# An attention block whose loop branches are announced at the head of the loop's body

## The chip, the cores and the metric

The kernel runs on one core of one Trainium2 chip. The metric is device time in microseconds (us), lower is better. Engines are TensorE (PE in the profile, its weight loads PEld), VectorE (DVE), ScalarE (ACT), GpSimd (POOL) and SyncE (SP).
## The reference

The input x is a batch of 16 images of 512 channels and 32 x 32 pixels, so 1024 tokens of 512 channels. All is float32.

```python
xt = x.reshape(B, C, N).transpose(0, 2, 1)                  # 16 x 1024 x 512
qkv = (xt @ W_qkv + b_qkv).reshape(B, N, 8, 3 * 64)
q, k, v = jnp.split(qkv, 3, axis=-1)
attn = jax.nn.softmax(jnp.einsum('bihd,bjhd->bhij', q, k) * 64 ** -0.5, axis=-1)
res = jnp.einsum('bhij,bjhd->bihd', attn, v).reshape(B, N, 512)
x = (res @ W_out + b_out + xt).transpose(0, 2, 1).reshape(B, C, H, W)
# second layer: a gate from the mean over pixels, added to every pixel
y = relu6(w_guide @ mean(x)); y = w_fuse @ y
y = relu6((y - bn_mean) * rsqrt(bn_var + 1e-5) * bn_gamma + bn_beta)
return x + y[:, :, None, None]
```

## The kernel before

Every engine has one hand-written program (one function per engine in the block), and the engines meet through counting semaphores alone. A float32 product is made of float32r terms: each operand is split into a high and a low part, and two or three matmuls are summed in PSUM.

A batch element is 8 heads of 16 units, so 128 units (UNITS is 16, STEPS is 128). In one unit TensorE makes a 128x512 tile of transposed scores (function scores, lines 1211 and 1212), ScalarE takes the exponential of it twice (lines 767 and 781: the part rounded to float32r, p_hi, and the full one, p_raw), GpSimd or VectorE takes the difference p_lo (lines 581 and 975), VectorE sums p_raw over the keys for the denominator (line 983), and TensorE multiplies p_hi and p_lo by the values three units later (LAG is 3; lines 1225 and 1230). Beside the units lies the side work, each at a fixed place of a hand-written table: projections of the next heads (qk, line 1149), row maxima for the softmax (line 1181 on TensorE, 928 on VectorE), shifts, denominators, the output projection (line 1128). SyncE copies the pieces of q and k between partitions.

Between two batch elements stands a seam: the value projection of the next element (line 1168) mixed with the last work of this one.

What repeats for every batch element is a loop of 15 rounds. It is not cut at the seam but in the middle of an element: each engine first works off units 0 to 63 of element 0, then enters the loop, whose body is units 64 to 127 of element b, the seam, and units 0 to 63 of element b + 1 (FIRST is 64). After the loop come units 64 to 127 of element 15 and the tail. So the branch back stands, on every engine on its own, between unit 63 and unit 64 of elements 1 to 14. It is taken 14 times; the fifteenth time the program falls through. There is no barrier at it, and no semaphore is reset. The five loops stand at lines 544 (SyncE), 632 (GpSimd), 853 (ScalarE), 1084 (VectorE) and 1345 (TensorE); the record of a branch carries the line of its loop. The first instructions of the body are register work of the counts that waits compare with.

In TensorE's function scores unit g waits for p_raw of unit g - 2 (two PSUM banks of scores); in ScalarE's attention a unit that is the first of a half head (as unit 64) writes its second exponential to ps_t and waits until VectorE has read the sum of the unit before from there (line 983); in VectorE's attention the sum of unit g - 1 is the first work of unit g.

Of the kernel before, what the change touches and what calls it, by code (L numbers as in the profile page):

```python
# [13 lines left out]
BATCH, C, TOK = 16, 512, 1024  # L14
# [191 lines left out]
def attention_block_kernel(nc, x, w_qkv, b_qkv, w_out, b_out, w_guide, w_fuse, gamma, beta, mean, var, out):  # L206
# [4 lines left out]
    with ExitStack() as ctx:  # L211
# [205 lines left out]
        def _(sp):  # L417
# [70 lines left out]
            def attention(b, first, end, prev):  # L488
                for g in range(first, end):
                    h, u = divmod(g, UNITS)  # L490
                    if u == COPY1_AT:
                        copy_q(b, h, 1)
                    if u == COPY0_AT and h + 1 < HEADS:
                        copy_q(b, h + 1, 0)
                    for item in beside(h, u):
                        if item[0] == "shift":
                            shift_operand(b, item[1], item[2])
                        if whole(item):
                            spread_high(b, item[1], item[2])
                            spread_low(b, item[1], item[2])  # L500
                    for of, half in due(DEN, h, u):
                        spread_den(b, of, half)
                    for of, half in due(RCP, h, u):
                        spread_rcp(b, of, half)
                    if prev and (h, u) == GATE_W_AT:
                        load_gate_w(b)
                    if not prev and (h, u) == GATE_KEPT_AT:
                        keep_gate_w()

            def seam(b):  # L510
                for item in SEAM:
                    if item[0] == "qk":
                        spread_high(b + 1, 0, item[1])
                        spread_low(b + 1, 0, item[1])
                        if item[1] == 0:
                            copy_q(b + 1, 0, 0)
                    if item[0] == "den":
                        spread_den(b, HEADS - 1, 1)
                    if item == ("v", 4, 1):
                        spread_rcp(b, HEADS - 1, 1)  # L520
                    if item[0] == "shift":
                        shift_operand(b + 1, 0, 0)
                    if item[0] == "qk early":
                        spread_high(b + 1, 1, 0)
                        spread_low(b + 1, 1, 0)
# [15 lines left out]
            spread_high(0, 1, 0)  # L541
            spread_low(0, 1, 0)
            attention(0, 0, FIRST, False)
            with sp.Fori(0, BATCH - 1) as b:
                attention(b, FIRST, STEPS, True)
                seam(b)
                attention(b + 1, 0, FIRST, True)
# [6 lines left out]
        def _(pool):  # L554
# [52 lines left out]
            def attention(b, first, end):  # L607
                for g in range(first, end):
                    h, u = divmod(g, UNITS)
                    if u % KT:  # L610
                        p_low(b, g)
                    for of, half in due(SUM_SPLIT, h, u):
                        split_sum(b, of, half)
                    for of, half in due(NORM, h, u):
                        normalise(b, of, half, (p_lo_done, n_add(b, add_of(g))))
                    for of, half in due(RES, h, u):
                        if of % 2:
                            split_res(b, of // 2, half)

            def end(b, has_next):  # L620
                split_sum(b, HEADS - 1, 1)
                normalise(b, HEADS - 1, 0, (sum_lo_done, n_head_half(b, 2 * HEADS - 1)))
                for j in range(X_BESIDE, 2 * CK) if has_next else []:
                    split_x(b + 1, j)
                split_res(b, PAIRS - 1, 0)
                normalise(b, HEADS - 1, 1, (res_lo_done, n_pair_half(b, 2 * PAIRS - 2)))
                split_res(b, PAIRS - 1, 1)
# [1 line left out]
            for k in range(CK):  # L629
                split_first_x(k)  # L630
            attention(0, 0, FIRST)
            with pool.Fori(0, BATCH - 1) as b:
                attention(b, FIRST, STEPS)
                end(b, True)
                attention(b + 1, 0, FIRST)
# [5 lines left out]
        def _(act):  # L641
# [174 lines left out]
            def seam(b, nb, prev):  # L816
                for item in SEAM:
                    if not prev and item in REST_AT:
                        split_rest(REST_AT.index(item))
                    if item[0] == "qk":  # L820
                        qk(nb, 0, item[1])
                    if item[0] == "v" and item[2] == V_PARTS - 1:
                        v(nb, item[1])
                    if item[0] == "shift":
                        shift(nb, 0, 0)
                    if item[0] == "qk early":
                        qk(nb, 1, 0)
                    if prev and item == ("pv", STEPS - 1):
                        bottom(b, HEADS - 1, 1, True)
                        load_x_seam(nb)  # L830
                    if prev and item == ("v", 1, 0):
                        split_sum(b, HEADS - 1, 1, True)
                    if prev and item in SEAM_X:
                        split_x(nb, X_BESIDE + SEAM_X.index(item))
                    if prev and item[0] == "den":
                        split_res(b, PAIRS - 1, 0)
                        den(b, HEADS - 1, 1, True)
                    if prev and item == ("v", 7, 0):
                        split_res(b, PAIRS - 1, 1)
# [10 lines left out]
            nc.scalar.activation(ident[:, :], ident_raw, ACT.Copy).then_inc(ident_done, 1)  # L850
            seam(0, 0, False)
            attention(0, 0, FIRST, False, True)
            with act.Fori(0, BATCH - 1) as b:
                attention(b, FIRST, STEPS, True, True)
                seam(b, b + 1, True)
                attention(b + 1, 0, FIRST, True, True)
# [14 lines left out]
        def _(dve):  # L871
# [114 lines left out]
            def attention(b, first, end, prev, has_next):  # L986

                chunk = 0
                for g in range(first, end):
                    h, u = divmod(g, UNITS)  # L990
                    if g:
                        use_p(b, g - 1)
                    for half, at in enumerate(QK_LOW):
                        for item in beside(*divmod(g - at, UNITS)) if g >= at else []:
                            if whole(item) and item[2] == half:
                                qk_lower(b, item[1], half)
                    for item in beside(h, u):
                        if item[0] == "max":
                            row_max(b, item[1], item[2])
                    for of, half in due(JOIN, h, u):  # L1000
                        join(b, of, half, prev)
                    for item in beside(*divmod(g - 1, UNITS)) if g else []:
                        if item[0] == "out":
                            out_add(b, *item[1:4], side_bank(item))
                    if has_next and g and (g - 1) % UNITS in X_AT.get((g - 1) // UNITS, ()):
                        split_x(b + 1, chunk)
                        chunk += 1
                    for item in tail(h, u) if prev else []:
                        tail_item(b - 1, item)
                    if not prev and (h, u) in SET_UP_AT:  # L1010
                        set_up(SET_UP_AT[h, u])
                    for of, half in due(RCP, h, u):
                        reciprocal(b, of, half)
                if end == STEPS:
                    use_p(b, STEPS - 1)
# [65 lines left out]

            seam(0, 0, False)
            attention(0, 0, FIRST, False, True)
            with dve.Fori(0, BATCH - 1) as b:
                attention(b, FIRST, STEPS, True, True)
                seam(b, b + 1, True)
                attention(b + 1, 0, FIRST, True, True)
# [9 lines left out]
        def _(pe):  # L1097
# [238 lines left out]
            def steady(b):  # L1336

                for item in SIDE_LAST.values():
                    left(item, *evacuated(b, item))
# [2 lines left out]
            pe.wait_ge(vec_loaded, 16 * 8)  # L1342
            seam(0, 0, False)
            attention(0, 0, FIRST, False, True)
            with pe.Fori(0, BATCH - 1) as b:
                steady(b)
                attention(b, FIRST, STEPS, True, True)
                seam(b, b + 1, True)
                attention(b + 1, 0, FIRST, True, True)
# [45 lines left out]
```

## Time and profile before

| what | value |
|---|---|
| time before, median of 3 runs | 4437.0 us (4431.46 to 4441.01) |
| the profiled execution's own time | 4429.48 us |
| its span, first to last instruction | 4427.7 us |
| granted TensorE clock, mean | 0.981 of full speed |
| TensorE matmuls busy | 4145.1 us (94%) |
| VectorE busy | 3515.9 us (79%) |
| ScalarE busy | 3158.4 us (71%) |
| GpSimd busy | 3164.0 us (71%) |

### The profile page before, as it was taken

To read this page: it belongs to the slowest core of one execution; us is meant where nothing else is said; L and a number is where in the kernel's file an instruction comes from. 1 tells how busy PE (TensorE), PEld (TensorE's weight loads), DVE (VectorE), ACT (ScalarE), POOL (GpSimd) and SP (SyncE) were. 2 spreads that over 40 slices of the span, in tenths; PEclk is the share of its full clock that TensorE was granted. 3 is DMA by queue.
4 is the path that set the end of the run, shared out by engine and by line. 5 is a ranking of instruction groups with operands and counts; after the bars stand their busy time and mean duration, and the time that the engine had idled before them with its cause. 6 is when DMAs were issued, how large, how long until landed. Compare 5 with 4: busy or idle time off the path is not lost.

```text
span 4427.7 us, 79717 instructions
## 1 busy us (share of the span) xinstructions
PE 4145.1 (94%) x17448; PEld 3209.7 (72%) x17448; DVE 3515.9 (79%) x6100; ACT 3158.4 (71%) x5897; POOL 3164.0 (71%) x2504
## 2 busy tenths in 40 slices
PE   7999999999999999999999999999999998999997
PEld 5777776777767777777777777777777776777775
DVE  5878878789787887878878788787888877788786
ACT  4767767678676786767867677676777767777676
POOL 3867867678676785767867678676786767768676
PEclk9999999999999999999999999999999999999998
DMA  3223223232232322323223232222323223232231
GB/s 97 77 63 89 61 56 90 64 90 59 61 89 59 93 60 65 85 68 90 59 74 76 61 94 63 79 68 63 88 62 88 66 61 85 62 93 61 58 90 49
DMA packets 243790, 322.81 MB, mean 73 GB/s; under 512 B 107952, under 2 KB 109488, under 8 KB 243248
## 3 DMA queue, kind: packets, MB, share of 16 engines
q1 hardware_dynamic: 203312, 218.24, 21.1%
q10 hardware_dynamic: 39936, 98.60, 6.8%
q14 instruction: 355, 2.91, 0.3%
q8 instruction: 187, 3.06, 0.3%
HBM read 113.26 MB, written 34.60 MB: 33 GB/s over the span
## 4 chain that ended last, share of the span: by engine, by line
PE 62%; DMA 15%; issue 7%; DVE 6%; ACT 3%; SPq 2%; POOL 2%; ACTq 0%; DVEq 0%; POOLq 0%
PE ps_p L1149 11%; PE ps_p L1181 9%; PE ps_s L1211 7%; PE ps_s L1212 7%; PE ps_o L1225 7%; PE ps_o L1230 7%; DMA k_twice<-q_both 6%; PE ps_p L1128 6%; PE ps_s L1168 6%; DMA q_both<-qk_low 3%; DMA den_sp<-side 3%; DMA rcp_dram<-rcp_sp 2%; DVE top_half L928 1%; DVE ps_t L983 1%; ACT p_raw L781 1%
## 5 line engine op out<-in xcount | busy, mean ns | idle before, releaser
L581 POOL TENSOR_TENSOR p_lo<-p_raw,p_hi 128x512 fp32r<-128x512 f32 x1792 | 2286.8, 1291 | 710.8 <-ACT p_raw L781 684.0
L928 DVE TENSOR_REDUCE top_half<-ps_p 128x1 f32<-128x512 f32 x2048 | 1398.9, 686 | 411.0 <-PE ps_p L1181 405.8
L767 ACT ACTIVATE p_hi<-ps_s 128x512 fp32r<-128x512 f32 x2048 | 1222.6, 597 | 587.0 <-PE ps_s L1212 536.1
L983 DVE TENSOR_TENSOR ps_t<-ps_t,p_raw 128x512 f32<-128x512 f32 x1536 | 1061.8, 691 | 92.6 <-ACT p_raw L781 87.9
L781 ACT ACTIVATE p_raw<-ps_s 128x512 f32<-128x512 f32 x1792 | 1071.5, 598 | 3.9 <-DVE ps_t L983 3.9
L1181 PE MATMUL ps_p<-k_twice,q_both 128*128 128x512 f32 x2048 | 838.4, 413 | 167.5 <-DMA q_both<-qk_low 106.9
L1211 PE MATMUL ps_s<-q_both,k_twice 128*128 128x512 f32 x2048 | 825.8, 403 | 55.8 <-issue 21.6
L1230 PE MATMUL ps_o<-p_lo,vv 128*128 128x512 f32 x2048 | 815.8, 398 | 2.2 <-POOL p_lo L581 2.2
L1225 PE MATMUL ps_o<-p_hi,vv 128*128 128x512 f32 x2048 | 817.7, 399 | 0.0
L1212 PE MATMUL ps_s<-q_shift,k_low 65*128 65x512 f32 x2048 | 815.7, 398 | 0.0
L1181 PEld LDWEIGHTS ps_p<-k_twice,q_both 128*128 128x128 f32 x2048 | 388.4, 190 | 387.3 <-issue 138.3
L1211 PEld LDWEIGHTS ps_s<-q_both,k_twice 128*128 128x128 f32 x2048 | 389.0, 190 | 179.4 <-issue 43.7
L596 POOL TENSOR_TENSOR res<-res,side 64x512 f32<-64x512 f32 x256 | 328.8, 1284 | 217.3 <-DMA side<-rcp_dram 201.0
L587 POOL TENSOR_TENSOR sum_lo<-p_sum,sum_hi 128x512 fp32r<-128x512 f32 x256 | 330.0, 1289 | 205.2 <-ACT sum_hi L729 200.9
L1230 PEld LDWEIGHTS ps_o<-p_lo,vv 128*128 128x128 f32 x2048 | 392.4, 192 | 103.7 <-POOL p_lo L581 15.1
L1225 PEld LDWEIGHTS ps_o<-p_hi,vv 128*128 128x128 f32 x2048 | 392.6, 192 | 87.7
L1212 PEld LDWEIGHTS ps_s<-q_shift,k_low 65*128 65x128 f32 x2048 | 388.9, 190 | 76.2
L1149 PE MATMUL ps_p<-x_hi,wqkv_hi 128*128 128x512 f32 x1024 | 409.9, 400 | 26.5 <-DVE wqkv_lo L888 26.4
L1149 PE MATMUL ps_p<-x_lo,wqkv_hi 128*128 128x512 f32 x1024 | 411.1, 401 | 0.0
L1149 PE MATMUL ps_p<-x_hi,wqkv_lo 128*128 128x512 f32 x1024 | 407.4, 398 | 0.0
L915 DVE SCALAR_TENSOR_TENSOR qk_low<-ps_p,b_qk,q_both 128x512 fp32r<-128x512 f32 x256 | 191.9, 750 | 142.8 <-ACT q_both L707 141.7
L707 ACT ACTIVATE q_both<-ps_p,b_qk 128x512 fp32r<-128x512 f32 x256 | 176.9, 691 | 159.3 <-PE ps_p L1149 156.3
(109 smaller groups left out, 5340.2 us busy)
## 6 DMA issues: line engine op xcount, KB each, us to landing
k_twice<-q_both SPq DMA_DIRECT2D x512, 128.0 KB, 2.6
k_low<-qk_low SPq DMA_DIRECT2D x256, 128.0 KB, 2.6
q_both<-qk_low SPq DMA_DIRECT2D x256, 128.0 KB, 2.2
q_shift<-q_both SPq DMA_DIRECT2D x256, 128.0 KB
side<-rcp_dram SPq DMA_DIRECT2D x256, 128.0 KB, 3.5
acc<-in_x_dram ACTq DMA_DIRECT2D x64, 512.0 KB, 5.8
out_dram<-acc ACTq DMA_DIRECT2D x64, 512.0 KB, 2.9
gate_w<-in_x_dram ACTq DMA_DIRECT2D x75, 256.0 KB, 2.7
```

The lines of the kernel that those rows point to most:

```text
L581: nc.gpsimd.tensor_tensor(out=p_lo[:, g % LO_BUFS, :], in0=p_raw[:, g % RAW_BUFS, :], in1=p_hi[:, g % HI_BUFS, :].bitcast(F32), op=ALU.sub ...
L587: nc.gpsimd.tensor_tensor(out=sum_lo[:, :], in0=p_sum[:, :], in1=sum_hi[:, :].bitcast(F32), op=ALU.subtract).then_inc(sum_lo_done, 1)
L767: nc.scalar.activation(p_hi[:, g % HI_BUFS, :], ps_s[:, g % SCORE_BANKS, :], ACT.Exp, scale=SCALE).then_inc(p_hi_done, 1)
L781: nc.scalar.activation(raw, ps_s[:, g % SCORE_BANKS, :], ACT.Exp, scale=SCALE).then_inc(p_raw_done, 1)
L928: nc.vector.tensor_reduce(out=top_half[:, 4 * half + block, kh:kh + 1], in_=side_bank(("max", h, i)), op=ALU.max, axis=AX_X).then_inc(max_ ...
L983: nc.vector.tensor_tensor(out=p_sum[:, :] if kt == KT - 1 else ps_t[:, :], in0=ps_t[:, :], in1=p_raw[:, g % RAW_BUFS, :], op=ALU.add).then ...
L1149: done = mm(side_bank(("qk", h, half)), *terms[i], start=(i == 0), stop=(i == len(terms) - 1))
L1181: mm(side_bank(("max", h, i)), q_both[:, h % 2, first:first + P], k_twice[:, h % 2, half_cols[kh]], start=True, stop=True).then_inc(max_ps, 1)
L1211: mm(to, k_twice[:, h % 2, keys], q_both[:, h % 2, half_cols[half]], start=True, stop=False)
L1212: mm(to, k_low[0:DK + 1, h % 2, keys], q_shift[0:DK + 1, half, :], start=False, stop=True).then_inc(score_ps, 1)
L1225: mm(to, vv[:, kt, h, :], p_hi[:, g % HI_BUFS, :], start=(kt == 0), stop=False)
L1230: mm(to, vv[:, kt, h, :], p_lo[:, g % LO_BUFS, :], start=False, stop=(kt == KT - 1)).then_inc(pv_ps, 1)
```

## The change

```diff
-            with sp.Fori(0, BATCH - 1) as b:
+            with nc.Fori(0, BATCH - 1, engines=[mybir.EngineType.SP], hint_back_edge=True) as b:
...
-            with pool.Fori(0, BATCH - 1) as b:
+            with nc.Fori(0, BATCH - 1, engines=[mybir.EngineType.Pool], hint_back_edge=True) as b:
...
-            with act.Fori(0, BATCH - 1) as b:
+            with nc.Fori(0, BATCH - 1, engines=[mybir.EngineType.Activation], hint_back_edge=True) as b:
...
-            with dve.Fori(0, BATCH - 1) as b:
+            with nc.Fori(0, BATCH - 1, engines=[mybir.EngineType.DVE], hint_back_edge=True) as b:
...
-            with pe.Fori(0, BATCH - 1) as b:
+            with nc.Fori(0, BATCH - 1, engines=[mybir.EngineType.PE], hint_back_edge=True) as b:
```

## Rows read from the trace of the kernel before

**Rows 1.** The page: busy time, the chain that ended last, and the instruction queues.
```profile
PE 4145.1 (94%) x17448; PEld 3209.7 (72%) x17448; DVE 3515.9 (79%) x6100; ACT 3158.4 (71%) x5897; POOL 3164.0 (71%) x2504
...
q14 instruction: 355, 2.91, 0.3%
q8 instruction: 187, 3.06, 0.3%
...
PE 62%; DMA 15%; issue 7%; DVE 6%; ACT 3%; SPq 2%; POOL 2%; ACTq 0%; DVEq 0%; POOLq 0%
```

**Rows 2.** Waits, whole span: who waited <- for whom: us, times, longest.
```profile
DVE p_sum L983 <- issue: 47.7, 14, 3.9
...
PE ps_s L1211 <- issue: 21.6, 14, 1.9
```

**Rows 3.** TensorE's loop line, whole span: ns min/median/max, first and last start.
```profile
L1345 PEldq COMPARE_BRANCH  x15: 79/3547/3963, 456.5 to 4279.9; - x15
```

**Rows 4.** The five loop lines, 450 to 470 us: branch, and first instruction behind it.
```profile
L1345 PEldq COMPARE_BRANCH  x1: 3732/3732/3732, 456.5 to 456.5; - x1
L1345 PEldq FUSED_REGOPS  x1: 50/50/50, 460.3 to 460.3; - x1
...
L1084 DVEq COMPARE_BRANCH  x1: 63/63/63, 458.1 to 458.1; - x1
L1084 DVEq FUSED_REGOPS  x1: 62/62/62, 462.2 to 462.2; - x1
...
L853 ACTq COMPARE_BRANCH  x1: 63/63/63, 459.0 to 459.0; - x1
L853 ACTq FUSED_REGOPS  x1: 50/50/50, 462.1 to 462.1; - x1
...
L632 POOLq COMPARE_BRANCH  x1: 45/45/45, 458.6 to 458.6; - x1
L632 POOLq FUSED_REGOPS  x1: 50/50/50, 462.2 to 462.2; - x1
...
L544 SPq COMPARE_BRANCH  x1: 54/54/54, 465.5 to 465.5; - x1
L544 SPq FUSED_REGOPS  x1: 60/60/60, 465.8 to 465.8; - x1
```

**Rows 5.** Windows, unit 60's start to unit 76's: busy us (count), clock, DMA.
```profile
178.05:206.36 28.31, 28.31 (x123) 22.30 (x122) 25.94 (x45) 22.80 (x43) 24.08 (x20) 1.00 0.24 57
452.10:482.82 30.72, 28.81 (x123) 22.12 (x122) 25.75 (x45) 22.96 (x43) 24.04 (x20) 1.00 0.24 54
4000.34:4030.90 30.56, 28.96 (x123) 22.11 (x122) 25.76 (x45) 22.96 (x43) 24.01 (x20) 1.00 0.25 56
4275.48:4304.13 28.65, 28.46 (x123) 22.19 (x122) 26.09 (x45) 22.80 (x43) 24.11 (x20) 1.00 0.25 57
```

**Rows 6.** Timeline around the first branch back: start, us, instruction, idle before.
```profile
456.62 0.40 PE L1211 MATMUL ps_s<-q_both,k_twice 128*128 128x512 f32 x1
...
460.51 0.50 PE L1211 MATMUL ps_s<-q_both,k_twice 128*128 128x512 f32 x1 [1.67 <-issue]
...
464.24 0.40 PE L1211 MATMUL ps_s<-q_both,k_twice 128*128 128x512 f32 x1
...
459.60 0.59 ACT L739 ACTIVATE side<-ps_o 64x512 f32<-64x512 f32 x1
...
463.22 0.58 ACT L781 ACTIVATE ps_t<-ps_s 128x512 f32<-128x512 f32 x1 [0.32 <-DVE p_sum L983]
...
458.21 0.68 DVE L928 TENSOR_REDUCE top_half<-ps_p 128x1 f32<-128x512 f32 x1
462.49 0.69 DVE L983 TENSOR_TENSOR p_sum<-ps_t,p_raw 128x512 f32<-128x512 f32 x1 [3.60 <-issue]
```

**Rows 7.** Timeline, units 63 and 64 of element 15, where the branch isn't taken.
```profile
4279.99 0.39 PE L1211 MATMUL ps_s<-q_both,k_twice 128*128 128x512 f32 x1
...
4282.10 0.40 PE L1211 MATMUL ps_s<-q_both,k_twice 128*128 128x512 f32 x1
```

## Prediction before the run

> **What bounds the kernel now.** I read the page first. TensorE's matmuls are busy 94% of the span and hold 62% of the chain that ended last; the next engine, VectorE, is busy 79% [rows 1]. So the kernel lives on TensorE never pausing, and anything that makes it pause 14 times counts 14 times. The change touches only the loop's branch, so the second view is the waits, and there the share of the chain called "issue" (7%, which has many causes) is to be searched for a part that repeats with the loop. It is there: VectorE waited 14 times for nothing that the profile shows ahead of line 983, 47.7 us in all, and TensorE 14 times ahead of line 1211, 21.6 us in all [rows 2]. Fourteen is the number of times that the branch is taken, and a unit's scores and the sum of the unit before are the first work of TensorE and of VectorE in the body.
>
> The third view is the loop's own line. On TensorE the branch instruction lasted 79 ns at the least, 3547 ns in the median and 3963 ns at the most, 15 records in all [rows 3]. The last, which falls through, started at 4279.9. On the other engines the branch's record is short and the time lies behind it. In the first of the 14 the branch stood at 456.5 on TensorE and lasted 3.73 us, so the body went on at 460.3. VectorE: branch at 458.1, next instruction at 462.2, 4.1 us. GpSimd: 458.6 to 462.2, 3.6 us. ScalarE: 459.0 to 462.1, 3.1 us. SyncE alone: 465.5 to 465.8, 0.3 us [rows 4]. Four engines stand still for 3 to 4 us after a taken branch, with no wait for data. The fifth doesn't, so a taken branch as such costs 0.3 us. What is missing on the four must be the code: the program comes in over queues of its own, 187 pieces of 16.4 KB (3.06 MB) and 355 of 8.2 KB (2.91 MB) [rows 1], so an engine holds only a piece of a long body.
>
> **What a branch back costs in the end.** Not 4 us, since the engines hold queued work and run side by side. Two stretches with the same work and no taken branch show the cost: the same sixteen units in element 0 (before the loop is entered) and in element 15 (the loop falls through). From the start of unit 60 to the start of unit 76 they take 28.31 and 28.65 us, mean 28.48. Elements 1 to 14 take 30.72 us in the first case and 30.56 in the last, with the same 123 matmul records and the same 45, 43 and 20 instructions on VectorE, ScalarE and GpSimd [rows 5]; the mean of all fourteen is 30.72, the least 30.25 and the most 31.99. So one taken branch costs 30.72 - 28.48 = 2.24 us, and fourteen cost 31.3 us. TensorE's own part can be read off: unit 63's scores to unit 64's took 3.89 us (456.62 to 460.51), with the pipe empty for 1.67 us; in element 15 the same step took 2.11 us (4279.99 to 4282.10) [rows 6, 7]. No transfer or engine of this kernel runs on a clock of its own: every wait is for other work of the loop, so once all engines are earlier they stay earlier, and I expect no give-back.
>
> **The change part by part.** It removes nothing from the program. If the hint brings the branch's target in beforehand:
>
> The stall on TensorE goes from 3.5 us to about SyncE's 0.3 us [rows 3, 4]. This lies under work: its branch starts at 456.5, and matmuls already queued run until 458.84 (460.51 less the idle 1.67) [rows 6], 2.3 us later. VectorE's branch stands 0.8 us ahead of the end of the work in its pipe (458.21 + 0.68), ScalarE's 1.2 us ahead (459.60 + 0.59) [rows 4, 6]. So 0.3 us is covered on all of these, and the whole 2.24 us goes. Both ends: 2.24 us if all is covered, 1.94 if 0.3 us stays visible. I take 2.24.
>
> The added instruction: no record of before shows one of its kind. The nearest rows are sequencer register work of 50 to 63 ns and SyncE's 0.3 us from branch to next instruction [rows 4]. Bounds: 0 and 0.3 us for each of 15 rounds, 0 to 4.5 us. It stands at the head of the body where TensorE has some 2 us of queued matmuls, so I take 0; if that cover were gone (a round that enters with an empty queue) it would cost its own length. On SyncE, which already goes on within 0.3 us, it can only add; SyncE runs behind the others' results (its branch is 9 us behind TensorE's), so up to 0.1 to 0.3 us might delay a copy. Nothing for the sum.
>
> The extra transfers of code: at the most one piece per engine and round, 15 x 4 pieces on queues that together hold 0.6% of the engines' time [rows 1]. Nothing.
>
> When the stall goes, what is late next? Behind it comes the ordinary state of element 15: matmul on matmul, and 28.65 us for the sixteen units [rows 5]. No other wait is within 2 us there.
>
> [...]
>
> Sum against the profiled execution: its own time is 4429.48 us, span 4427.7. 4429.5 - 14 x 2.24 = 4429.5 - 31.3 = 4398.2 us. That execution was 7.5 us faster than the median of the three runs, 4437.0. What is timed will be a median, so I move the sum there: 4437.0 - 31.3 = 4405.7, rounded 4406 us, 0.7% faster.
>
> **The rivals.**
>
> Rival 1, the hint isn't heeded: the engine reads code only in sequence and the target is fetched after the branch as now. For it: the stall is nearly the same in all fourteen cases (30.25 to 31.99 us for the stretch), and the program has been fetched in plain pieces. Against it: nothing in the trace. Time: 4437 plus 0 to 4.5 us of added instructions, so 4437 to 4441.
>
> Rival 2, only some engines profit. The misses lie side by side, and both sides have to go. If VectorE, ScalarE and GpSimd are served but TensorE isn't, TensorE's 3.89 - 2.11 = 1.78 us per branch stay (the step's time without a branch taken off) [rows 6, 7] and 2.24 - 1.78 = 0.46 us goes: 6.4 us, 4431. If TensorE is served and VectorE isn't, nothing is won: unit 66's scores need unit 64's second exponential, which waits for VectorE's sum (462.49) and runs at 463.22 for 0.58 us, and unit 66 stands at 464.24 already [rows 6]. So 4431 to 4437. The same would happen if the target's piece is there but the next one comes late because the body's head lies near a piece's end.
>
> Rival 3, slower. The hint stands at the very start of the body, a whole round (some 273 us: fourteen rounds from 456.5 to 4279.9 [rows 3]) before the branch. If the engine fetches the named piece at once, it displaces the piece that runs or the next in sequence, which must come again, and at the branch the target has long been displaced. The branch then costs what it does now, and each round pays one more miss near the body's head, of the same kind and in the same units. Its price is the measured 2.24 us: 15 x 2.24 = 33.6 us, 4471. It decides from the point at which fetching is tied to reading the hint and not to coming near the branch. For it: the branch of SyncE, with a short body, is already served, so the store does keep what is near. Against it: code arrives at 0.6% of the transfer time, so a single piece fetched in excess should be repaired while queued work runs; half the price or nothing is likelier than all of it.
>
> **How the numbers follow.** A difference of 0.2% (9 us) is about what a measurement of this kernel can tell from none. Chances: forecast 0.76, rival 2 0.10, rival 1 0.08, rival 3 0.06. The forecast's own range is 4399 to 4413: the cost per branch of 1.94 to 2.24 us gives 4406 to 4410, and the three runs before lay from 4431.46 to 4441.01, some 5 us to either side. To leave no more than 2 in 10 out the range takes in rival 2 as far as 4433. Faster by over 0.2%: the forecast and a part of rival 2 where the served engines win more, 0.79. Same: 0.15, the rest of rival 2, rival 1 and a mild rival 3. Slower: 0.06.
>
> **What would show it.** In the profile after, TensorE's branch record should last 0.1 to 0.4 us in all 15 cases instead of 3.5; the gap from branch to next instruction should be under 0.5 us on VectorE, ScalarE and GpSimd; both 14-fold "issue" waits should be gone; units 60 to 76 should take 28.3 to 28.9 us in all elements. If the branch is quick but these units still take 30.7 us, the miss has moved to the next piece of code. If branches last 3.5 us still, the hint isn't heeded. If units right behind the head of the body lose time that elements 0 and 15 don't, rival 3 holds. The forecast fails too if the branch costs go but the rounds (now some 273 us each) don't become 2.2 us shorter, because another wait took the place.

## The result and the profile after

The changed kernel takes 4405.87 us in the median of 7 runs (4401.15 to 4425.4). Before, measured with it, takes 4436.93 us (4426.64 to 4441.01). The two medians lie 31 us apart, as forecast (4406 us). The ratio, which weighs all runs, is 0.9945 with a 95% interval of 0.9924 to 0.9967: 24 us faster, between 15 and 34. The profiled execution took 4405.87 us, with a span of 4404.1 us.

The page after, busy times and the queues that bring the code (against [rows 1]):

```profile
PE 4146.4 (94%) x17448; PEld 3216.9 (73%) x17448; DVE 3519.5 (80%) x6100; ACT 3156.1 (72%) x5897; POOL 3165.6 (72%) x2504
...
q14 instruction: 316, 2.59, 0.3%
q8 instruction: 174, 2.85, 0.3%
```

No engine does less work. But fewer pieces of code are fetched: 174 instead of 187 of the large ones and 316 instead of 355 of the small ones, 13 and 3 x 13 fewer, about one for each taken branch and served engine.

TensorE's loop line over the whole span (columns as in [rows 3]), and the loop lines at the first branch back, 450 to 470 us (against [rows 4]):

```profile
L1345 PEldq BRANCH_PREFETCH_HINT  x15: 36/36/45, 183.2 to 3982.7; - x15
...
L1345 PEldq COMPARE_BRANCH  x15: 88/357/404, 456.7 to 4252.9; - x15
```
```profile
L1345 PEldq COMPARE_BRANCH  x1: 404/404/404, 456.7 to 456.7; - x1
L1345 PEldq BRANCH_PREFETCH_HINT  x1: 36/36/36, 457.2 to 457.2; - x1
...
L1084 DVEq COMPARE_BRANCH  x1: 90/90/90, 458.3 to 458.3; - x1
L1084 DVEq BRANCH_PREFETCH_HINT  x1: 39/39/39, 458.9 to 458.9; - x1
...
L853 ACTq COMPARE_BRANCH  x1: 81/81/81, 459.3 to 459.3; - x1
L853 ACTq BRANCH_PREFETCH_HINT  x1: 36/36/36, 459.8 to 459.8; - x1
...
L632 POOLq COMPARE_BRANCH  x1: 63/63/63, 458.8 to 458.8; - x1
L632 POOLq BRANCH_PREFETCH_HINT  x1: 31/31/31, 459.3 to 459.3; - x1
```

The branch's median on TensorE fell from 3547 to 357 ns. From branch to next instruction VectorE needs 0.54 us in the mean of fourteen (3.92 before), ScalarE 0.43 (2.86), GpSimd 0.42 (3.38). The hint costs 36 ns on TensorE.

The windows from unit 60's start to unit 76's, elements 1, 14 and 15 (against [rows 5]):

```profile
452.33:480.63 28.30, 28.30 (x123) 22.27 (x122) 26.23 (x45) 22.79 (x43) 24.09 (x20) 1.00 0.26 58
3977.82:4006.12 28.30, 28.30 (x124) 22.31 (x122) 26.23 (x45) 22.82 (x43) 24.07 (x20) 1.00 0.26 59
4248.47:4277.40 28.93, 28.48 (x123) 22.18 (x122) 26.14 (x45) 22.86 (x43) 24.20 (x20) 1.00 0.26 59
```

In elements 1 and 14 TensorE is now busy through the whole window. The mean of the fourteen is 28.46 us (28.27 to 29.10), 2.26 us less than before: 31.6 us. From here on "the stretch" is this window.

### The profile page after: what moved, and what is told of

Same layout as the page of the kernel before. It is cut to its first block, busy times and chain, and to the rows that moved or that the text cites. A ratio compares the mean times of both kernels' runs of the same rounds, so it can differ in the third digit from the quotient of the medians.

```text
span 4404.1 us, 79792 instructions
## 1 busy us (share of the span) xinstructions
PE 4146.4 (94%) x17448; PEld 3216.9 (73%) x17448; DVE 3519.5 (80%) x6100; ACT 3156.1 (72%) x5897; POOL 3165.6 (72%) x2504
## 4 chain that ended last, share of the span: by engine, by line
PE 62%; DMA 17%; issue 5%; DVE 4%; ACT 3%; SPq 2%; POOL 2%; ACTq 0%; DVEq 0%; POOLq 0%
PE ps_p L1149 11%; PE ps_p L1181 9%; PE ps_s L1211 7%; PE ps_s L1212 7%; DMA k_twice<-q_both 7%; PE ps_o L1225 7%; PE ps_o L1230 7%; PE ps_p L1128 6%; PE ps_s L1168 6%; DMA q_both<-qk_low 4%; DMA den_sp<-side 3%; DMA rcp_dram<-rcp_sp 3%; SPq L432 1%; ACT p_raw L781 1%; PE ps_p L1237 1%
```

## The experiments

Before's median differs between chips: 4437, 4411.5, 4420.1 and 4418.2 us in the four groups of runs. So a time is compared only with before's in its own group, and mechanisms are read from stretches. One profile is one execution, and its total scatters by 10 us or more.

Much of this scatter is TensorE's granted clock. In the profiles it stands at full speed (1.00 in the windows) and falls 25 to 47 times to half of it for some microseconds (0.50 from 465.30 to 466.50 us of experiment 1), mostly in units 44 to 53 and in the seam. Over before's runs within a group, 0.001 less of mean granted clock goes with 4.0 to 4.8 us more time. "Corrected for the clock" below means an estimate: each run's time multiplied by its mean granted clock, then averaged. It carries some 2 to 5 us of uncertainty. The first group has no clock on record for before's single runs.

**1. The hint on TensorE alone.**

```diff
-            with pe.Fori(0, BATCH - 1) as b:
+            with nc.Fori(0, BATCH - 1, engines=[mybir.EngineType.PE], hint_back_edge=True) as b:
```

> TensorE's loop alone carries the hint, the other four loops are as before. Units 60 to 76 took 30.72 us with a taken branch before and 28.46 us after. Theory A (the misses of the engines lie side by side, and VectorE's and ScalarE's alone hold the whole cost): TensorE's branch falls to about 0.1 us, VectorE, ScalarE and GpSimd still need 3 to 4 us, and the stretch stays at 30.4 to 30.7 us; the total stays within 5 us of before. Rival B (TensorE bounds the kernel, so its own stall of 1.78 us is what counts): the stretch falls to about 28.9 us and the total by 25 us.

Ratio 0.999 (0.9967 to 1.0013), nothing gained. TensorE's branch fell to 357 ns, but the stretch took 31.12 us in the mean of fourteen, in two kinds near 30.2 (six rounds) and 31.8 (eight). The loop lines of TensorE and VectorE at the second branch, and the timeline of TensorE's line 1211 there (units 64, 65, 66), of the row-maximum matmul ahead of unit 66 (line 1181), and of ScalarE and VectorE:

```profile
L1345 PEldq COMPARE_BRANCH  x1: 348/348/348, 732.9 to 732.9; - x1
...
L1084 DVEq COMPARE_BRANCH  x1: 63/63/63, 734.4 to 734.4; - x1
L1084 DVEq FUSED_REGOPS  x1: 63/63/63, 738.0 to 738.0; - x1
```
```profile
735.02 0.39 PE L1211 MATMUL ps_s<-q_both,k_twice 128*128 128x512 f32 x1
...
737.09 0.39 PE L1211 MATMUL ps_s<-q_both,k_twice 128*128 128x512 f32 x1
...
739.69 0.50 PE L1181 MATMUL ps_p<-k_twice,q_both 128*128 128x512 f32 x1 [1.52 <-DVE qk_low L915]
740.02 0.39 PE L1211 MATMUL ps_s<-q_both,k_twice 128*128 128x512 f32 x1
...
739.01 0.58 ACT L781 ACTIVATE ps_t<-ps_s 128x512 f32<-128x512 f32 x1 [0.28 <-DVE p_sum L983]
...
738.28 0.69 DVE L983 TENSOR_TENSOR p_sum<-ps_t,p_raw 128x512 f32<-128x512 f32 x1 [3.05 <-issue]
738.89 0.74 DVE L915 SCALAR_TENSOR_TENSOR qk_low<-ps_p,b_qk,q_both 128x512 fp32r<-128x512 f32 x1
```

Units 64 and 65 start on time and unit 66 comes 2.93 us after 65 instead of 1.16. The pause has moved by two units. It stands ahead of the row-maximum matmul of unit 65, whose PSUM bank VectorE's line 915 has to read first: VectorE's code comes late, so its sum (738.28), then line 915 (738.89, done at 739.63), then this matmul (739.69). Over the span this wait came 14 times, once a branch. The exponential of unit 64, which unit 66's scores need and which the prediction named, was done at 739.59; it would have held TensorE nearly as long, but it isn't the wait that ended last.

```profile
PE ps_p L1181 <- DVE qk_low L915: 22.6, 14, 1.8
```

What makes two kinds is the clock. In the eight slow rounds TensorE's granted clock fell to half for a time right behind this pause, and its matmuls started 0.43 instead of 0.23 us apart (in element 1 at 465.54, 465.97, 466.40). The windows of elements 1 and 2 (columns as in [rows 5]; the clock, 0.95 and 1.00, is third from the end):

```profile
452.31:484.16 31.85, 30.12 (x123) 23.36 (x122) 26.15 (x45) 22.90 (x43) 24.15 (x20) 0.95 0.23 52
728.43:758.63 30.20, 28.68 (x124) 22.25 (x122) 25.77 (x45) 22.99 (x43) 24.11 (x20) 1.00 0.24 56
```

Such a fall costs 1.6 us. In before it happened in 2 of the 14 stretches in each profile (those of 31.9 to 32.0 us), in the changed kernel in none. Without it the stretch takes 30.21 us here, 30.51 and 30.41 in the two profiles of before. That TensorE bounds the kernel does not make its own stall the one that counts. Theory A holds for the wait, though the mean of 31.12 lies above its range of 30.4 to 30.7, by the clock; rival B falls.

**2. The hint on all but TensorE.** The same edit on the other four loops.

> All loops but TensorE's carry the hint. Theory A: the other engines go on in under 0.5 us, TensorE's branch still lasts about 3.5 us or, with fewer fetches beside it, somewhat less, and the stretch of units 60 to 76 falls by only 0.46 us to 30.2 to 30.3 us; total 6 us less than before. If the fetch gets quicker because the others don't fetch at that moment (theory C, the fetches slow each other), TensorE's branch lasts under 3 us and the stretch takes 29.5 us or less, total 15 us less. Rival B: the stretch stays at 30.7 us less nothing.

The stretch took 29.98 us (29.78 to 30.37), 0.7 us less than before instead of the 0.46 expected. The clock fell in none of these stretches; against before's twelve without a fall (30.51 and 30.41 us) the gain is 0.43 to 0.53 us, as expected. The ratio 0.9996 (0.9977 to 1.0015) can't tell 6 or 10 us from nothing. TensorE's branch lasted 3.4 us in the median (3.5 before). So the fetch there isn't much quicker when no one else fetches, and theory C falls.

```profile
L1345 PEldq COMPARE_BRANCH  x15: 79/3373/3673, 454.8 to 4257.2; - x15
```

**3. The hint on all but VectorE.**

> All loops but VectorE's carry the hint. Theory A: VectorE goes on some 3.4 to 4 us after its branch, unit 64's sum and the second exponential behind it are late, and the stretch stays at 30.2 to 30.7 us, nearly the cost of before, though TensorE, ScalarE and GpSimd are all served. If VectorE alone fetches, its fetch may be quicker than the 3.9 us in company (theory C): under 3 us and a stretch under 29.8 us. Rival B (TensorE is what counts): 28.5 us.

The stretch took 30.94 us (30.07 to 31.93), though TensorE, ScalarE and GpSimd were served: as much as before. The kinds are two again, 30.24 us in eight rounds and 31.87 in the six in which the clock fell. VectorE, fetching nearly alone, took 3.72 us from branch to next instruction (3.92 and 3.77 in the profiles of before), so theory C falls here too. This is one profile, without further runs. The waits of this kernel, whole span:

```profile
DVE p_sum L983 <- issue: 45.1, 14, 3.4
PE ps_p L1181 <- DVE qk_low L915: 23.0, 14, 1.8
```

Experiments 1 to 3 together: 0.7 us goes when the others are served and TensorE isn't, nothing when TensorE is and VectorE isn't, 2.2 us when all are.

**4. The hint two units ahead of the branch.**

```diff
-                attention(b + 1, 0, FIRST, True, True)
+                attention(b + 1, 0, FIRST - 2, True, True)
+                hint()
+                attention(b + 1, FIRST - 2, FIRST, True, True)
```

(on every engine alike, in a loop that is otherwise the same, closed by the same marked branch)

> The hint stands two units ahead of the branch (the branch comes some 2 us later) on all engines, not at the head of the body. Theory D (the fetch starts when the hint is read, if the target isn't there): the fetch of 3.5 us overlaps with the two units, the branches last 1 to 1.5 us and the stretch takes about 28.5 to 29.5 us. Theory E (the target is fetched when the sequencer comes to the piece of code that holds the branch, and the hint has to be known by then): the hint comes too late, nothing changes against before, stretch 30.7 us, total within 5 us of before. On TensorE, whose pieces of code hold the most instructions, the two theories are told apart best.

Ratio 1.0028 (1.0006 to 1.005), slower than before; stretch 30.63 us. The lines of hint (1391) and branch (1393) at the second branch:

```profile
L1391 PEldq BRANCH_PREFETCH_HINT  x1: 40/40/40, 724.4 to 724.4; - x1
...
L1391 ACTq BRANCH_PREFETCH_HINT  x1: 40/40/40, 725.0 to 725.0; - x1
...
L1391 ACTq FUSED_REGOPS  x1: 50/50/50, 731.8 to 731.8; - x1
```
```profile
L1393 PEldq COMPARE_BRANCH  x1: 2062/2062/2062, 725.9 to 725.9; - x1
...
L1393 ACTq COMPARE_BRANCH  x1: 54/54/54, 728.4 to 728.4; - x1
```

On TensorE 1.5 us of lead and 2.06 us of branch make 3.6 us, what the branch took before. That fits a fetch that starts when the hint is read, with the lead as what it saves (theory D), on this engine. On ScalarE 3.4 us of lead saved nothing (3.4 us from branch to next, 2.7 to 2.9 in profiles of before), on VectorE a lead of 3 us saved 0.6 us, on GpSimd a lead of 2.1 us saved 0.1 to 0.3. Neither theory holds for all engines. The pieces fetched were 188 and 355, not one fewer than before. The stretch is as before, so it doesn't explain the slower time; 2 us of its 12 are left when corrected for the clock.

The transfers themselves can be told apart for TensorE alone, whose pieces are the 16.4 KB ones (187 fall to 174 with its hint alone, experiment 1). Where they start, around the fourteen branches, from the branch's start:

| kernel | ahead of the branch | at or behind it |
|---|---|---|
| before | 14.4 to 15.4 us | 1.0 to 1.6 and 4.1 to 4.7 us |
| changed | 12.0 to 14.8 us | 1.0 to 1.6 us |
| hint at the seam (experiment 5) | 11.7 to 12.8 us | 1.0 to 1.5 us |
| hint two units ahead | 14.0 to 15.4 us | one 0.5 us ahead to 0.1 us behind, one 2.6 to 3.4 us behind |

The late hint is followed by a transfer 1.0 to 1.6 us after it, as theory D has it. With the early ones none starts between the one 12 to 15 us ahead of the branch and the branch itself, and TensorE isn't held up: the target came no later than that one, which stands where before fetches a piece too. So on TensorE theory E's point of time agrees with the early hints and theory D's with the late one. TensorE's pieces hold the most instructions, some 256 (experiments 9 and 10).

**5. The hint at the seam**, some 157 us ahead of the branch.

> The hint stands at the seam, half a round (some 130 us) ahead of the branch instead of a whole round. The run with the hint 2 us ahead cut TensorE's branch by just the lead (1.5 us of lead, 2.15 us of branch instead of 3.7). Theory D' (the target is fetched some time between the hint and the branch and is kept; any lead over 4 us is enough): as the changed kernel, stretch 28.3 to 28.7 us, branch to next instruction under 0.6 us. Rival I (the engine fetches when the hint is read and the store turns over in between, so that the full round works only because hint and target lie in the same piece of code): the hint at the seam does nothing, stretch 30.7 us.

Stretch 28.40 us, branch to next 0.42 to 0.54 us, pieces 174 and 316: as the changed kernel. Rival I falls. For the branch the head of the body isn't a special place: 157 us of lead serve as well as a whole round of some 271. The total gains less, ratio 0.996 (0.9943 to 0.9976) beside 0.994 for the changed kernel in this group. Experiment 7 shows where the rest may lie: at unit 20 this kernel takes 2.48 us, the changed one 2.05.

**6. Three bodies written out per round, no hint.**

```diff
-            with pe.Fori(0, BATCH - 1) as b:
-                steady(b)
+            with pe.Fori(0, BATCH - 3, 3) as first:
+                for b in (first, first + 1, first + 2):
+                    steady(b)
```

> No hint; the loop's body is written out three times and the loop runs 5 rounds, so 4 branches are taken and 10 of the 14 are gone. Theory A (a taken branch to a far place costs 2.24 us and code read in sequence costs nothing): the four remaining edges still cost 30.7 us per stretch, the ten others take 28.3 to 28.7 us, and the total is 22 us less than before. Rival F (the cost comes with the place of the work, not with the branch): all fourteen stretches stay near 30.7 us and the total stays.

Ratio 1.0002 (0.9986 to 1.0017): nothing gained. Of the ten stretches without a branch five took 28.3 to 28.4 us, as expected, and five 29.7 to 30.0. The four with a branch took 30.4, 33.6, 35.1 and 30.4, with TensorE's branch up to 5.8 us and a fall of the clock in the two longest. The fourteen stretches are only 10 us shorter together.

SyncE now stands still too. Its body of some 200 instructions (201 records a round) was served without a hint (0.3 us from branch to next in before); three times as long (585 records), it takes 2.7 to 2.9 us. So the same branch is cheap or dear with the length of the loop behind it, which is the reading of the stall that the prediction drew from SyncE alone. Its loop line at the first branch:

```profile
L544 SPq COMPARE_BRANCH  x1: 54/54/54, 1003.0 to 1003.0; - x1
L544 SPq FUSED_REGOPS  x1: 60/60/60, 1005.9 to 1005.9; - x1
```

SyncE also shows what makes the slow five slow (timeline, SyncE; here at a place without a branch):

```profile
723.75 1.16 SPq L432 DMA_DIRECT2D k_twice<-q_both  x2
724.97 0.59 SPq L440 DMA_DIRECT2D k_low<-qk_low  x1
729.28 0.46 SPq L443 DMA_DIRECT2D q_both<-qk_low  x1
```

The second copy of q waits until k_twice has landed. That took until 729.28, and unit 68's row maxima wait for it; in the changed kernel the same pair stands at 460.60 and 463.88. Why the copy lands 2 us later in every third round I can't say. What holds is that code read in sequence has no stall of its own at these places; that fewer branches bring their full price is not shown.

**7. Before and after again, on another chip.**

> The kernel before once more, for a second profile. Two chips gave medians of 4437 and 4411 us for it, so a profile of another kernel can be compared only with one of before from the same chip. Theory A: units 60 to 76 take 30.2 to 32 us with a taken branch here too, mean near 30.7. Rival G (the 25 us between the chips are code fetches that run faster there): mean 29.5 us or less.

> The changed kernel once more beside before, on whichever chip this call gets. Theory A: the fourteen stretches of units 60 to 76 take 28.3 to 29.1 us, 14 x 2.2 = 31 us less than before, and the total is 31 us less, since every other wait is relative. Rival H (part of it is given back: the engines reach a transfer that isn't ready): the stretches gain 31 us as well, but the total only 15 to 25 us, and units 16 to 48 and the seam take the rest. The first measurement had 24 us (0.9945, interval 0.9924 to 0.9967), which leaves both open.

Before's stretch took 30.63 us here (30.27 to 32.03) with one profiled execution of 4410.35 us, so rival G falls. The clock explains most of the difference between the two profiles of before: 171 and 142 us at half clock, worth 14 of the 19 us between them if each such us costs half of one. The changed kernel: ratio 0.994 (0.992 to 0.9961), stretch 28.39 us. A third time, with experiment 8:

> The changed kernel beside the two above. Units 20 and 24 at 2.05 and 2.25 us, stretch of the branch 28.3 to 28.6 us, total 22 to 27 us (0.5 to 0.6%) under before, as on two chips so far.

Ratio 0.9912 (0.9885 to 0.994), stretch 28.43 us. So the ratios of the three groups give 24, 27 and 39 us and the medians 31, 27 and 35, where the stretches give 31; the last is more than the 22 to 27 expected. Corrected for the clock, the second and the third group give 31 us each (4336 to 4305 and 4338 to 4307). So the total shows no give-back, and rival H isn't borne out.

The units outside the stretch aren't all as before, though. In the mean over 15 rounds, before in its two profiles, the changed kernel in its three:

| unit | before, us | changed, us | over 15 rounds |
|---|---|---|---|
| 24 | 1.91, 1.92 | 2.24 to 2.26 | 5 us lost |
| 20 | 1.75, 1.84 | 1.95 to 2.13 | 2 to 5 us lost |
| 114 | 2.61, 2.66 | 2.28 to 2.37 | 4 to 5 us gained |
| 8 | 2.19, 2.20 | 2.09 to 2.10 | 1 us gained |

Line 1211 at unit 24 and 25 of element 6, with line 1181 (row maxima) between, in the second profile of before and then in the second of after:

```profile
1737.81 0.40 PE L1211 MATMUL ps_s<-q_both,k_twice 128*128 128x512 f32 x1
...
1738.74 0.39 PE L1181 MATMUL ps_p<-k_twice,q_both 128*128 128x512 f32 x1
...
1739.73 0.39 PE L1211 MATMUL ps_s<-q_both,k_twice 128*128 128x512 f32 x1
```
```profile
1717.24 0.39 PE L1211 MATMUL ps_s<-q_both,k_twice 128*128 128x512 f32 x1
...
1718.46 0.50 PE L1181 MATMUL ps_p<-k_twice,q_both 128*128 128x512 f32 x1
...
1719.49 0.40 PE L1211 MATMUL ps_s<-q_both,k_twice 128*128 128x512 f32 x1
...
1718.46 0.19 PEld L1181 LDWEIGHTS ps_p<-k_twice,q_both 128*128 128x128 f32 x1 [0.56 <-DMA k_twice<-q_both]
```

**8. An idle instruction in the hint's place, no hint.**

```diff
             with pe.Fori(0, BATCH - 1) as b:
+                pe.nop(nofuse=True)
```

(on every engine; it becomes one register move at the head of the body, 34 to 43 ns on TensorE)

> No hint: one idle register move stands at the head of each loop's body, at the place where the changed kernel has its hint, so all later code lies one place further on as there. Profiles so far: against before the changed kernel loses 0.33 us per round at unit 24 (1.92 to 2.25 us, there the wait is for the copy of k) and 0.30 us at unit 20 (1.75 to 2.05), 9.5 us in all. Theory J (the shift by one place does it: the fetch of the next piece of code moves in time and meets the copies of q and k): units 20 and 24 are as slow as in the changed kernel, the taken branches cost 30.4 to 30.7 us per stretch as in before, and the total is 5 to 10 us above before. Rival K (the hint itself does it): units 20 and 24 take 1.75 and 1.92 us, total as before.

Stretch 30.43 us, ratio 1.0 (0.998 to 1.0019). Unit 24 took 2.26 us, unit 20 1.73, unit 114 2.35 and unit 8 2.10. The wait is the same one as above (timeline of TensorE's weight loads; the line has moved to 1185):

```profile
1733.79 0.19 PEld L1185 LDWEIGHTS ps_p<-k_twice,q_both 128*128 128x128 f32 x1 [0.56 <-DMA k_twice<-q_both]
```

So the loss at unit 24 comes from the shift of the code by one place, as theory J has it; that at unit 20 doesn't. But the shift also gives: at unit 114 TensorE waits for VectorE (line 946) in either kernel, 0.65 us in the second profile of before and 0.31 in that of the changed kernel, element 6:

```profile
1909.25 0.50 PE L1181 MATMUL ps_p<-k_twice,q_both 128*128 128x512 f32 x1 [0.65 <-DVE acc L946]
```
```profile
1888.11 0.50 PE L1181 MATMUL ps_p<-k_twice,q_both 128*128 128x512 f32 x1 [0.31 <-DVE acc L946]
```

Losses and gains of the shift cancel to within 1 us, and the total, for which I expected 5 to 10 us more than before, is that of before: 0 us of difference when corrected for the clock.

**9. The hint, and the code's old places restored** by 127 idle semaphore instructions (255 on TensorE) ahead of the loop.

> The changed kernel with 127 idle semaphore instructions ahead of the loop on SyncE, GpSimd, ScalarE and VectorE and 255 on TensorE, where these engines wait for the first loads anyway; with the hint that makes 128 and 256, so that the rest of the body lies at the same place in its piece of code (8 KB on the four, 16 KB on TensorE) as before. Theory J: units 20 and 24 are back at 1.75 and 1.92 us, the branches stay cheap (28.3 to 28.7 us), and the total is 31 us under before plus at most 5 us for a later start: 26 to 31 us less, up to 9 us less than the changed kernel. Rival K: 2.05 and 2.25 us as in the changed kernel.

Unit 24 took 1.92 us again and unit 114 2.66, the times of before; unit 20 took 2.26, where theory J had 1.75. The stretch took 28.50 us. The pieces fetched were 175 and 320 instead of the changed kernel's 174 and 316: 255 instructions more on TensorE are one more piece of 16.4 KB (3.06 MB in 187), 127 more on each of the other four are one more of 8.2 KB (2.91 MB in 355) apiece. Ratio 0.9954 (0.9935 to 0.9974), slower than the changed kernel, since the filler cost far more than I allowed for: TensorE's 255 idle instructions ran from 0.8 to 39.9 us, and unit 0's scores start at 83.3 us instead of 67 to 69. Worked out without these 15 us it would be 4381 us, beside 4383 for the changed kernel in this group, no difference that can be told. The other kernels say whose code matters. Unit 24 took 1.92 to 1.94 us wherever VectorE has nothing added ahead of it in the round (experiments 1, 3 and 4) and 2.24 to 2.26 wherever it has (2, 5 and 8); unit 114, which in experiment 5 still stands ahead of the hint, took 2.64 to 2.75 in 1, 3, 4 and 5 and 2.35 in 2 and 8. So at both it is VectorE's code. How its place reaches the copy of k, by a fetch of code that meets it as theory J has it or in another way, is not shown.

**10. The loop's head laid 17 instructions ahead of the end of a piece of code.**

```diff
-            with nc.Fori(0, BATCH - 1, engines=[mybir.EngineType.PE], hint_back_edge=True) as b:
+            with nc.Fori(0, BATCH - 1, engines=[mybir.EngineType.PE], hint_back_edge=True,
+                         head_slot={mybir.EngineType.PE: 239}) as b:
```

> The changed kernel with each loop's head laid at slot 239 of a piece of code of 256 instructions, so that 17 instructions behind the branch's target the next piece is needed. Rival L (the hint brings in one piece alone, the next must then be fetched while the engine stands): each engine stalls some 17 instructions behind the head, and the stretch takes 29.5 to 30.7 us instead of 28.46. Theory M (the next piece is fetched behind the target as in any sequence, and queued work covers it): 28.3 to 28.8 us. What I hold likelier is L for at least VectorE, which is through 17 instructions in 2 to 3 us and needs 3.5 us for a fetch: about 29.5 us.

The stretch took 31.11 us (30.29 to 32.80), no better than before, with the hint in place. VectorE, ScalarE and GpSimd were served (0.60 us or less in the mean of fourteen), and VectorE, for which I held rival L likelier, shows no pause behind the head. TensorE wasn't served: its loop line over the span (the first of the 16 is a jump ahead of the loop), and its idle time just behind the head (timeline, TensorE; units 64 and 65 stand at 721.15 and 725.28):

```profile
L1345 PEldq COMPARE_BRANCH  x16: 88/2100/2385, 182.0 to 4236.7; - x16
```
```profile
721.15 0.49 PE L1211 MATMUL ps_s<-q_both,k_twice 128*128 128x512 f32 x1 [0.42 <-DMA q_shift<-q_shift]
...
724.24 0.51 PE L1149 MATMUL ps_p<-x_hi,wqkv_hi 128*128 128x512 f32 x1 [1.66 <-DVE top_half L928]
...
725.28 0.39 PE L1211 MATMUL ps_s<-q_both,k_twice 128*128 128x512 f32 x1
```

There are two costs. The branch lasts 2.1 us again, since with this head the branch stands near the beginning of its own piece (counted from the 2628 records of a round, some 50 places behind it), which looks like the short lead of experiment 4: here too a transfer of a 16.4 KB piece starts from 0.6 us ahead of the branch to its very start in all fourteen cases, and the one before it 26.5 us ahead or more. And a second pause of 1.66 us comes in unit 64, where the next piece is needed. The profile names VectorE's row maximum for it, which had long been done; that it is the fetch is read from the place, 17 records of TensorE's behind the end of the branch (720.80; 17 in twelve of the fourteen rounds, 18 in two; 256 less 239 is 17), and from a transfer of a 16.4 KB piece that starts at 721.53. VectorE's branch, counted the same way from 795 records, stands some 10 places behind the beginning of its piece and was served all the same, so a simple rule on the branch's place isn't established. Neither L nor M holds as stated: one engine of five stalls, and the stretch lies above L's 30.7 us. The single time, 4393.71 us, lies 24 us under before's median all the same, and that is mostly the clock: 0.986 instead of 0.981 in the median of before's runs, and corrected for it 5 us are left. The clock fell in 3 of the 14 seams instead of 12 or 13, and the seam took 36.5 us instead of 38.2 to 38.6 (against all profiles of before and of the changed kernel). Units 40 to 48 took 14.5 us instead of 15.9 to 16.6. Which of the moved pieces does that is open, and the likeliest place to look for more: in the seam alone it is 25 us.

## Why the prediction was right, and where not

**The reading of the stall** held. The fourteen "issue" waits were code that wasn't there: they are gone from VectorE's sum and TensorE's scores, with the same instructions before and after, and experiment 6 brings the stall to SyncE by the length of its body alone. The four engines now need 0.4 to 0.5 us after the branch (VectorE 0.54), where I took 0.3 us from SyncE, and it is covered as I said.

**The price of 2.24 us per branch** held: 2.26 in the first pair of profiles, 2.24 in the second (30.63 to 28.39). Elements 0 and 15 were a good measure of what is left when the stall goes. But the price isn't stall alone: 2.0 us are, and the rest is the half clock in 2 of before's 14 stretches, of which the prediction knew nothing. The sign I had set for whole rounds can't be read: they became 1.7 us shorter in the first pair of profiles (272.9 to 271.2) and 3.1 in the second (272.1 to 268.9), for the clock falls in other places too. I wrote that no other wait was within 2 us; unit 68 shows one, up to 0.8 us for the copy of q in single rounds, 0.2 us in the mean.

**The hint's own cost** held as nothing: 36 ns under queued work. "At the most one piece more" was wrong in sign. About one piece less is fetched per branch and engine (13 for 14 branches), but only in the kernels where that engine is served (187 to 174 falls with TensorE's hint alone, 355 to 316 with the others', and neither with the late hint). That fits with the hint replacing a piece next in sequence that was fetched for nothing: around a branch TensorE has three transfers before and two in the changed kernel (experiment 4).

**"No give-back"** held in the sum, but not for the reason given. Waits aren't all relative: one more instruction at the head moves all others of its engine by a place (VectorE has 794 records a round in before), which costs 5 us at unit 24 and gives 4 to 5 at unit 114 and 1 at unit 8. I had priced the instruction by its duration and not by its length in the code; that the two sides cancel is luck. The 2 to 5 us lost at unit 20 are a give-back that I had put at nothing. Experiments 8 and 9 rule the shift out there and leave the cause open. It appears where TensorE and others are served together (1.95 to 2.26 us, and most, 2.48, with the hint at the seam), and not where TensorE isn't or is alone (1.65 to 1.74).

**The clock** is what the sum lacked. "No transfer or engine of this kernel runs on a clock of its own" leaves out that TensorE's granted clock changes in these profiles, which moves a single run by more than 10 us. That the first median fell within 1 us of the forecast is therefore luck: the interval of that ratio spans 19 us, and the ratios of the three groups span 15.

**Rival 1** fell: code isn't read in sequence alone here, for with the hint TensorE's branch takes 357 ns instead of 3547 and one transfer fewer. **Rival 2**'s asymmetry is confirmed in both directions, with 0.7 us for the 0.46 I gave, 0.2 of it by the clock. Its path on VectorE's side had the wrong last wait: TensorE waits for the bank that line 915 reads, not for unit 64's exponential. Its clause on a head near a piece's end is what experiment 10 found on TensorE. **Rival 3** fell: units behind the head are as in element 15, and the head and the seam serve alike. Its condition isn't met on TensorE, where the early hint adds no transfer (174 with the hint at the head or at the seam, 187 without one); that a piece fetched at once would displace one in use, no run shows.

## What to carry to other kernels

Look for waits without a releaser whose count is the number of times that a loop is closed, and compare the round's work around the branch with the same work where no branch is taken: the difference, not the branch's own record, is the price. Engines that miss side by side hide one another, so a cure on the bound engine alone can measure as nothing (ratio 0.999 here, experiment 1). Here the hint paid when it was read 157 us or a whole round ahead of the branch; 1.5 us ahead it saved 1.5 us on TensorE, and a whole round ahead 1.5 us there and nothing of the stretch with the loop's head laid elsewhere (experiment 10). Any instruction added to a large body moves all code behind it: here that cost 5 us at one place and gave 5 or 6 at others, beside the 31 us it was added for. An idle instruction in its place is the control. And before a difference of 10 us in 4400 is explained, compare the granted clock of the runs.

## What was not expected of the hardware

- Hints half a round ahead (157 us) and a whole round ahead served alike; 1.5 us ahead saved 1.5 us of 3.7 on TensorE, and 3.4 us ahead saved nothing on ScalarE.
- One idle instruction at the head of five loop bodies made TensorE wait 0.33 us a round longer for a copy, 24 units into the next batch element (1.92 to 2.26 us), and 0.3 us less for VectorE at unit 114; 127 more ahead of the loops (with the hint at the head) undid both.
- A pause of 1.4 to 1.8 us on TensorE was followed by half clock in 14 of 28 rounds (experiments 1 and 3), which cost 1.6 us more, as much as the pause.
- SyncE's taken branch cost 0.3 us in a body of some 200 instructions and 2.7 to 2.9 us in one three times as long.
- Laying the loop's head at another place in its piece of code took the whole gain of the stretch away (28.4 to 31.1 us) with the hint in place.
- Idle semaphore instructions ahead of the loops (127 on four engines, 255 on TensorE) put the first scores off by 15 us.
